# Expert slots of a decoder layer summed on chip from one-hot products, with another order of the group norm

## The chip, the core and the metric

The kernel runs on one core of a Trainium2 chip. That core has five engines, each with its own queue: TensorE (PE in the profile; its weight loads are PEld), VectorE (DVE), ScalarE (ACT), GpSimd (POOL) and SyncE (SP), which here only issues DMAs. The time is the device time of one launch in microseconds. The kernel before took 1218.32 us as the median of three runs (1217.48 to 1219.59).

## The reference

One decoder layer over x of shape 4 x 1024 x 256, three blocks, each added to x after a layer norm:

1. a linear attention with 16 heads of 16 channels: five mixed streams (w, k, v, r, g), a decay, scores below and above the diagonal, then a group norm over each head of the result (that is where the group norm of this case stands), a gate and the output product W_o;
2. a cross attention over 154 context rows;
3. a mixture of 8 experts, each token going to two of them. Its core, cut:

```python
idx1, idx2 = the two best experts of each token; g1, g2 = their gates, normalised
loc1 = cumsum(mask1) - mask1                       # place in the expert, first choices
loc2 = cumsum(mask2) - mask2 + sum(mask1)          # second choices come behind them
keep = loc < C                                     # C = 1024 places in an expert
disp[idx * C + loc] += tokens * keep               # 8 x 1024 rows of 256
eo = gelu(disp @ w_gate) @ w_down                  # per expert, 256 -> 1024 -> 256
out = g1 * keep1 * eo[f1] + g2 * keep2 * eo[f2]
```

So for every place (slot) of every expert the kernel needs the row number of its token and that token's gate, and all of that depends on data.

## The kernel before

The program has two blocks, each with its own instruction streams; a barrier of all engines stands between them. `attention` does the first two thirds of the layer, and the routing, in four batches of 1024 tokens (8 tiles of 128). `experts` then does the 8 experts one after another.

**Order of work.** Every engine runs its own hand-written program in order, and semaphores tie them. PSUM is dealt out by two lists: three units of 1024 columns, taken in turn by the steps of `unit_order()`, and two banks of 512 columns, by `bank_order()`. A step may start when the step three places (or two) earlier in its list has been drained. A step moved in a list changes what its neighbours wait for.

**The head of a batch.** TensorE makes the mixed streams (line 505 mixes, line 429 multiplies). In the part that the change touches it does, in order: the key stream, the mixing for g (which waits until VectorE has drained a unit of the keys, lines 1107 and 1108), the streams r and g. VectorE scales each mixing (line 1069) and GpSimd adds x to the v and g mixes (line 1307, `mix`); the g stream waits for the second of these.

**The score loop.** 16 steps n (two channel halves c of 8 tiles). At each, TensorE makes the scores of step n (line 597) and the values of step n-2 (lines 616 to 626), ScalarE copies the scores out (line 888), VectorE chooses by the diagonal (line 1159). Into the second half is woven the group norm of the first half, by `NORM_AFTER`: squares (ScalarE, 870), `var0` (TensorE, 634), square root (ScalarE, 895), reciprocal (VectorE, 1163), `rs0`, which spreads the factors over channels (TensorE, 640), then the three VectorE operations of `gated` (1131, 1133, 1135). The second half of the channels goes in two halves of tokens: `var1a`, `rs1a`, `var1b`, `rs1b`, on half of the partitions and 256 columns each (876 and 1141). `output` (674) multiplies by W_o; its unit `o0` covers tokens 0 to 511, `o1` the others, and VectorE adds them to x (1150, `residual`). Layer norm, cross attention and the second layer norm follow, then the routing.

**The routing.** From the logits VectorE finds each token's two experts, its place in each (`pre`, counts by matmuls) and its gates, and from these `slot_u`, a cell number. GpSimd stores the pair (row number, gate) of each of the 2 x 8 tiles into `table` in device memory by 16 indirect DMAs (line 1300): those of batches 0 to 2 during the next batch's head, between `mix` for v and `mix` for g; those of batch 3 at the very end of the block, where it also waits for all of them to land.

**The experts.** For each expert GpSimd gathers its 8 x 128 cells from `table` (1415), VectorE turns them into row numbers, gates and destinations (`look_up`, `prepare`, lines 1543 to 1554), GpSimd gathers the 8 x 128 token rows (1420). TensorE transposes them (1469), ScalarE and VectorE split rows and weights into a high and a low part (1511, 1517, 1518; 1559, 1564, 1568), and TensorE does the two products three times over (1449 to 1451, 1459 to 1461) with gelu between (1525, 1526, 1592). GpSimd adds the results to `out` row by row (1433). The gathers of experts 0 and 1 stand ahead of everything in the block; those of expert e+2 run under expert e.

## Time and profile before

| | |
|---|---|
| three runs, median | 1218.32 us |
| the profiled execution | 1221.16 us |
| its span, first to last instruction | 1219.4 us |
| PE busy | 986.6 us, 81% of the span, mean granted clock 0.89 |
| DVE, ACT, POOL busy | 682.2, 507.8 and 416.2 us |
| indirect DMAs of 2-word cells | 64 stores (L1300, 79.7 us of POOL), 64 gathers (L1415, 67.1 us of POOL) |

The profiled execution is the yardstick of every duration; it took 2.84 us more than the median. The share of an engine is an average over stages with different limits: the four batches end near 772 us, and the experts' first product starts near 830 us.

### The profile page before, as it was taken

The numbers are of one execution on the slowest core, as the hardware profiler recorded it, in microseconds if no ns is written. First come the engines' busy times: TensorE is split into PE (matmuls) and PEld (weight loads), VectorE is DVE, ScalarE is ACT, GpSimd is POOL, SyncE is SP. The second block draws the span as 40 slices with busy tenths as digits, with TensorE's granted clock in tenths as the row PEclk, the third lists the DMA queues.
The fourth block names the chain that finished last, engine by engine and source line by source line (L and its number), as shares of the span: only waits on it lengthen the run. The fifth ranks groups of instructions, "written<-read, shape, count | busy, mean of one in ns | idle before, by whom it ended". The sixth has DMA issues, their size and how long they took to land. (4 is left out here: it accounts for less than half of the span.)

```text
span 1219.4 us, 20808 instructions
## 1 busy us (share of the span) xinstructions
PE 986.6 (81%) x8723; PEld 750.7 (62%) x8723; DVE 682.2 (56%) x1278; ACT 507.8 (42%) x662; POOL 416.2 (34%) x307
## 2 busy tenths in 40 slices
PE   4888787888787887877888876007999999999995
PEld 3445465635465535555535565005989989989985
DVE  5855568775668774568974564212434434444441
ACT  2256523148533147633247622014354354454450
POOL 2110011350011450011450010555778677677324
PEclk9887888799998787898888897558999999999998
DMA  6000011000021000010100002033245245145213
GB/s 210 1 1 2 2 61 50 21 1 3 2 61 67 4 1 3 2 61 32 39 1 2 2 22 70 1 91 109 54 94 135 42 102 134 41 105 130 27 18 35
DMA packets 48930, 55.92 MB, mean 46 GB/s; under 512 B 7633, under 2 KB 44486, under 8 KB 48710
## 3 DMA queue, kind: packets, MB, share of 16 engines
q1 hardware_dynamic: 32454, 37.67, 9.8%
q0 software_dynamic: 16384, 16.92, 8.3%
q8 instruction: 69, 1.13, 0.4%
q14 instruction: 23, 0.19, 0.1%
HBM read 36.49 MB, written 18.09 MB: 45 GB/s over the span
## 5 line engine op out<-in xcount | busy, mean ns | idle before, releaser
L1433 POOL DMA_INDIRECT out<-added,now_dest x64 | 133.7, 2089 | 69.1 <-DVE added L1575 53.2
L1459 PE MATMUL unit<-dn_hi,hid_hi 128*128 128x256 f32 x512 | 146.7, 286 | 0.0
L1461 PE MATMUL unit<-dn_hi,hid_lo 128*128 128x256 f32 x512 | 144.9, 283 | 0.0
L1460 PE MATMUL unit<-dn_lo,hid_hi 128*128 128x256 f32 x512 | 144.9, 283 | 0.0
L1592 DVE TENSOR_TENSOR hid_lo<-wide,hid_hi 128x1024 fp32r<-128x1024 f32 x64 | 78.3, 1225 | 106.0 <-ACT hid_hi L1526 106.0
L1525 ACT ACTIVATE wide<-unit 128x1024 f32<-128x1024 f32 x64 | 65.8, 1029 | 122.3 <-PE unit L1451 118.1
L1321 POOL MEMSET kf<- 128x1024 f32 x4 | 4.1, 1022 | 302.7 <-PE bank L626 302.7
L1449 PE MATMUL unit<-rows_hi,up_hi 128*128 128x512 f32 x256 | 101.0, 394 | 4.2 <-ACT hid_hi L1526 2.8
L429 PE MATMUL unit<-mixed,mat_t 128*128 128x512 f32 x192 | 95.8, 657 | 8.6 <-DVE kb L1108 4.4
L1450 PE MATMUL unit<-rows_lo,up_hi 128*128 128x512 f32 x256 | 100.7, 393 | 0.0
L1451 PE MATMUL unit<-rows_hi,up_lo 128*128 128x512 f32 x256 | 100.5, 393 | 0.0
L1460 PEld LDWEIGHTS unit<-dn_lo,hid_hi 128*128 128x128 f32 x512 | 98.3, 192 | 0.0
L1459 PEld LDWEIGHTS unit<-dn_hi,hid_hi 128*128 128x128 f32 x512 | 98.3, 192 | 0.0
L1461 PEld LDWEIGHTS unit<-dn_hi,hid_lo 128*128 128x128 f32 x512 | 98.3, 192 | 0.0
L1300 POOL DMA_INDIRECT table<-entry,slot_u x64 | 79.7, 1246 | 48.7 <-DVE slot_u L1036 30.4
L1291 POOL TENSOR_TENSOR rstd<-var,half_power 128x4 f32<-128x4 f32 x24 | 27.1, 1131 | 191.7 <-DVE var L971 191.7
L1415 POOL DMA_INDIRECT cell<-table,now_at x64 | 67.1, 1049 | 46.4 <-issue 17.4
L1420 POOL DMA_INDIRECT rows<-tokens,row x64 | 65.6, 1024 | 37.1 <-DVE row L1548 19.7
L429 PEld LDWEIGHTS unit<-mixed,mat_t 128*128 128x128 f32 x192 | 39.4, 211 | 61.6 <-issue 54.8
L1307 POOL TENSOR_TENSOR mixed<-mixed,xt 128x1024 f32<-128x1024 f32 x16 | 34.4, 2175 | 98.9 <-DVE mixed L1069 98.8
L1469 PE MATMUL bank<-cst,rows 128*128 128x128 f32 x128 | 20.1, 293 | 56.5 <-DMA rows<-tokens,row 56.5
L1526 ACT ACTIVATE hid_hi<-unit 128x1024 fp32r<-128x1024 f32 x64 | 65.3, 1020 | 0.0
(242 smaller groups left out, 2204.7 us busy)
## 6 DMA issues: line engine op xcount, KB each, us to landing
up_stage<-w_gate SPq DMA_DIRECT2D x8, 1024.0 KB, 5.8
dn_stage<-w_down SPq DMA_DIRECT2D x8, 1024.0 KB, 10.7
x_in<-x SPq DMA_DIRECT2D x4, 1024.0 KB, 5.3
out<-xb SPq DMA_DIRECT2D x4, 1024.0 KB, 4.5
tokens<-xn SPq DMA_DIRECT2D x4, 1024.0 KB, 4.5
decay<-mask SPq DMA_DIRECT2D x4, 616.0 KB, 4.2
q_wide<-mats SPq DMA_DIRECT2D x8, 256.0 KB, 6.5
out<-v_pad SPq DMA_DIRECT2D x1, 1024.0 KB, 7.4
```

The costliest lines, as they stand in the source:

```text
L429: mm = pe.matmul(o[:, a:z], lhs[c], rhs[c][:, a:z], start=c == 0, stop=c == len(lhs) - 1)
L1300: pool.indirect_dma_start(table, bass.IndirectOffsetOnAxis(slot_u[:, t, k:k + 1], 0), entry[:, t, k, :], None).then_inc(scattered, 16)
L1415: pool.indirect_dma_start(cell[:, t, :], None, table, bass.IndirectOffsetOnAxis(now_at[:, t:t + 1], 0)).then_inc(cell_loaded, 16)
L1433: pool.indirect_dma_start(out, bass.IndirectOffsetOnAxis(now_dest[k][:, t:t + 1], 0), added[k][:, t, :], None, compute_op=ALU.add).then_in ...
L1449: pe.matmul(o, lh, rh, start=i == 0, stop=False)
L1450: pe.matmul(o, lh, rl, start=False, stop=False)
L1451: mm = pe.matmul(o, ll, rh, start=False, stop=i == n - 1)
L1459: pe.matmul(o, hi, dn_hi[k][:, f, :], start=f == 0 and t == 0, stop=False, skip_group_check=True)
L1460: pe.matmul(o, hi, dn_lo[k][:, f, :], start=False, stop=False, skip_group_check=True)
L1461: return pe.matmul(o, lo, dn_hi[k][:, f, :], start=False, stop=f == NF - 1, skip_group_check=True)
L1525: act.activation(wide[f % 2][:], unit[f % 2][:], ACT.Gelu).then_inc(gelu_ready, 1)
L1592: dve.tensor_tensor(hid_lo[:, f, :], wide[f % 2][:], hid_hi[:, f, :], ALU.subtract).then_inc(hid_ready, 1)
```

## The change

`table` goes. A slot number is split into a tile and a lane: lane = place mod 128, tile = 128-slot tile of the 64 (8 experts x 8 tiles). For each batch and choice k, and each of 8 token tiles, two one-hot arrays are built: `lane_hot` (128 tokens x 128 lanes, in the memory of `xn`) and `tile_hot` (128 tokens x 64 tiles, once times the row number and once times the gate, in the memory of `xb`). Their product over tokens, summed over token tiles in PSUM, is the wanted table, lane by tile (`expert_cells`, 16 matmuls of 128 x 128 x 128), and VectorE adds it to `cells` (`add_cells`). Second choices get their place counted from the end of the expert, so that no total is needed until the last batch; `experts_slots` then masks and makes `row`, `gate` and `dest` for all experts at once, and the gathers of cells, `look_up` and `prepare` go.

In batches 1 to 3 GpSimd builds the one-hot arrays of the batch before (48 instructions where the 16 stores were), and `cells` is a new step in the list of units behind the keys. For batch 3 VectorE and GpSimd share them at the end of the block.

The group norm: `rs0` and `rs1a` come one step later; each later half goes on all partitions and 128 columns; VectorE's operations are spread over the steps; ScalarE's table for the square root is loaded at step 8 by a dummy operation; the products with W_o are taken by channel half; and both `residual` follow the last `gated`.

```diff
-NORM_AFTER = {2: "var0", 4: "rs0", 6: "var1a", 8: "rs1a"}
+NORM_AFTER = {2: "var0", 5: "rs0", 6: "var1a", 9: "rs1a"}
...
+HEAD_UNIT_STEPS = ["mix20", "mix21", "dw0", "dw1", "v0", "v1", "mix30", "mix31", "k0", "k1"]
+LATER_HEAD_UNIT_STEPS = ["mix40", "mix41", "r0", "r1", "g0", "g1", "ktf0", "ktf1", "ktb0", "ktb1", "P"]
...
-        order += [(b, n) for n in HEAD_UNIT_STEPS + score_steps() + TAIL_UNIT_STEPS]
+        order += [(b, n) for n in HEAD_UNIT_STEPS] + [(b - 1, "cells") for _ in range(1) if b]
+        order += [(b, n) for n in LATER_HEAD_UNIT_STEPS + score_steps() + TAIL_UNIT_STEPS]
...
+            def expert_cells(b):
+
+                o = unit_is_free(pe, b, "cells")
+                for k in range(2):
+                    pe.wait_ge(lanes_hot, b * 2 + k + 1)
+                    pe.wait_ge(tiles_hot, b * 2 + k + 1)
+                    for t in range(NT):
+                        mm = pe.matmul(o[:, k * 2 * NS:(k + 1) * 2 * NS], lane_hot[:, t, k, :],
+                                       tile_hot[:, t, k].rearrange("p w s -> p (w s)"), start=t == 0, stop=t == NT - 1)
+                mm.then_inc(fills(b, "cells"), 1)
...
+                    expert_cells(b - 1)
                 mixing(b, G)
                 stream(b, R)
...
                 def half_norm(step, h):
 
                     o = bank_is_free(pe, b, step)
-                    what, ready = (variances, sq_ready) if step[0] == "v" else (spread, rs_ready)
-                    pe.wait_ge(ready, b * 3 + h + 2)
-                    what(o, (2 * h, 2 * h + 1)).then_inc(bank_fills(b, step), 1)
+                    if step[0] == "v":
+                        pe.wait_ge(sq_ready, b * 3 + h + 2)
+                        mm = variances(o, 512 * h, P)
+                    else:
+                        pe.wait_ge(rs_ready, b * 3 + h + 2)
+                        mm = spread(o, rs[:, h * P:(h + 1) * P], P)
+                    mm.then_inc(bank_fills(b, step), 1)
...
+                pe.wait_ge(yg_ready, b * 3 + 1)
+                output(0, 0)
+                half_norm("var1b", 1)
+                output(1, 0)
+                half_norm("rs1b", 1)
                 pe.wait_ge(yg_ready, b * 3 + 2)
-                output(0, 0)
                 output(0, 1).then_inc(fills(b, "o0"), 1)
-                half_norm("var1b", 1)
                 context(b)
-                output(1, 0)
-                key_or_value(b, "kx", "Wk")
-                half_norm("rs1b", 1)
-                key_or_value(b, "vx", "Wv")
                 pe.wait_ge(yg_ready, b * 3 + 3)
                 output(1, 1).then_inc(fills(b, "o1"), 1)
+                key_or_value(b, "kx", "Wk")
+                key_or_value(b, "vx", "Wv")
                 folded(b)
...
-                    act.activation(sd[rows, :], k[rows, 0:256], ACT.Sqrt, bias=eps[rows, :]).then_inc(bank_drains(b, step), 1)
+                    act.activation(sd[:, h * P:(h + 1) * P], k[:, 0:P], ACT.Sqrt, bias=eps[:]).then_inc(bank_drains(b, step), 1)
...
+                    if n == NT:
+                        act.activation(root[:], eps[:], ACT.Sqrt)
...
+                dve.scalar_tensor_tensor(lane[:], steps[:], -float(P), rank[:], ALU.mult, ALU.add)
+                dve.scalar_tensor_tensor(tile[:], steps[:], float(P), over[:], ALU.mult, ALU.add).then_inc(slots_ready, 1)
...
+                dve.drain()
+                dve.wait_ge(rows_stored, b * 32 + 48)
+                shape = [P, NT, P]
+                dve.tensor_tensor(lane_hot[:, :, k], cv["lane"].unsqueeze(1).broadcast_to(shape),
+                                  lane[:, :, k:k + 1].broadcast_to(shape), ALU.is_equal).then_inc(lanes_hot, 1)
...
+            def tiles_one_hot(b, k):
+
+                shape = [P, NT, NS]
+                dve.drain()
+                dve.tensor_tensor(tile_hot[:, :, k, 1], cv["tile"].unsqueeze(1).broadcast_to(shape),
+                                  tile[:, :, k:k + 1].broadcast_to(shape), ALU.is_equal)
+                dve.drain()
+                dve.tensor_tensor(tile_hot[:, :, k, 0], tile_hot[:, :, k, 1], token[:].unsqueeze(2).broadcast_to(shape), ALU.mult)
+                dve.drain()
+                dve.tensor_tensor(tile_hot[:, :, k, 1], tile_hot[:, :, k, 1],
+                                  share[:, :, k:k + 1].broadcast_to(shape), ALU.mult).then_inc(tiles_hot, 1)
...
+            def add_cells(b):
+
+                u = unit_is_full(dve, b, "cells")
+                dve.tensor_tensor(cells[:].rearrange("p k w s -> p (k w s)"), cells[:].rearrange("p k w s -> p (k w s)"),
+                                  u[:, 0:4 * NS], ALU.add).then_inc(drains(b, "cells"), 1)
...
+                    dve.tensor_tensor(last[:, 1, w], last[:, 1, w], not_first[:], ALU.mult)
+                dve.drain()
+                dve.tensor_tensor(row[:], last[:, 0, 0], last[:, 1, 0], ALU.add)
+                dve.tensor_tensor(gate[:], last[:, 0, 1], last[:, 1, 1], ALU.add)
+                dve.tensor_tensor(nobody[:], nobody[:], last[:, 0, 0], ALU.add)
+                dve.drain()
+                dve.tensor_tensor(dest[:], nobody[:], last[:, 1, 0], ALU.add)
...
+                if b:
+                    add_cells(b - 1)
                 scale(b, G)
...
+                def reciprocals(h):
+                    return dve.reciprocal(rs[:, h * P:(h + 1) * P], sd[:, h * P:(h + 1) * P])
+
+                def half_factors(h):
+                    bank_is_drained(dve, b, ("var1a", "var1b")[h])
+                    reciprocals(h).then_inc(rs_ready, 1)
...
                         unit_is_drained(dve, b, "var0")
-                        dve.reciprocal(rs, sd).then_inc(rs_ready, 1)
+                        reciprocals(0)
                     if n == NT + 4:
+                        reciprocals(1).then_inc(rs_ready, 1)
+                    if n == NT + 5:
                         u = unit_is_full(dve, b, "rs0")
-                        gated(0, slice(0, S), u[:], drains(b, "rs0"))
+                        normalized(0, slice(0, S), u[:], drains(b, "rs0"))
+                    if n == NT + 6:
+                        dve.drain()
+                        affine(0, slice(0, S))
                     if n == NT + 7:
+                        dve.drain()
                         half_factors(0)
+                        gated(0, slice(0, S))
                 half_gated(0)
-
-
                 half_factors(1)
-                dve.wait_ge(rows_stored, b * 32 + 32)
+                half_gated(1)
+                dve.wait_ge(rows_stored, b * 32 + 16)
                 residual(0)
...
                 if not more:
+                    for k in range(2):
+                        if k == 0:
+                            lanes_one_hot(b, k)
+                        tiles_one_hot(b, k)
                     experts_slots()
...
+            def lanes_one_hot(b, k):
+
+                pool.wait_ge(slots_ready, b + 1)
+                pool.wait_ge(rows_stored, b * 32 + 48)
+                for t in range(NT):
+                    i = pool.tensor_scalar(lane_hot[:, t, k], cv["lane"], lane[:, t, k:k + 1], None, ALU.is_equal)
+                i.then_inc(lanes_hot, 1)
+
+            def tiles_one_hot(b, k):
+
+                for t in range(NT):
+                    pool.tensor_scalar(tile_hot[:, t, k, 0], cv["tile"], tile[:, t, k:k + 1], token[:, t:t + 1],
+                                       ALU.is_equal, ALU.mult)
+                    i = pool.tensor_scalar(tile_hot[:, t, k, 1], cv["tile"], tile[:, t, k:k + 1], share[:, t, k:k + 1],
+                                           ALU.is_equal, ALU.mult)
+                i.then_inc(tiles_hot, 1)
 
...
                 if b:
-                    routed(b)
-                    for i in range(2 * NT):
-                        scatter(i)
+                    for k in range(2):
+                        lanes_one_hot(b - 1, k)
+                        tiles_one_hot(b - 1, k)
                 mix(b, G)
...
-                    routed(b + 1)
-                    for i in range(2 * NT):
-                        scatter(i)
-
-                    pool.wait_ge(scattered, B * 16 * 2 * NT)
-                    pool.sem_inc(route_free, 1)
+                    lanes_one_hot(b, 1)
...
-                pool.wait_ge(at_ready, e + 1)
-                pool.sem_inc(pool_waited, 1)
-                for t in range(CT):
-                    pool.indirect_dma_start(cell[:, t, :], None, table,
-                                            bass.IndirectOffsetOnAxis(now_at[:, t:t + 1], 0)).then_inc(cell_loaded, 16)
-                pool.wait_ge(row_ready, e + 1)
-                pool.sem_inc(pool_waited, 1)
+                if e >= 2:
+                    for j in range(2):
+                        pool.wait_ge(rt_drained[j], e * 2 - 1)
                 for t in range(CT):
                     pool.indirect_dma_start(rows[k][:, t, :], None, tokens,
-                                            bass.IndirectOffsetOnAxis(row[k][:, t:t + 1], 0)).then_inc(rows_loaded[t // 2], 16)
+                                            bass.IndirectOffsetOnAxis(row[:, e, t:t + 1], 0)).then_inc(rows_loaded[k][t // 2], 16)
...
-                if fetches:
-                    look_up(e + 2)
...
-                if fetches:
-                    prepare(e + 2, k)
```

GpSimd from the layer norms of one batch to the end of the next batch's head. Before (`table` is the cells' table, `mixed` the two mixes):

```order
L1291 TENSOR_TENSOR rstd<-var,half_power 128x4 x6
L1307 TENSOR_TENSOR mixed<-mixed,xt 128x2x512 x2
L1300 DMA table<-entry,slot_u 24576x2 x16
L1307 TENSOR_TENSOR mixed<-mixed,xt 128x2x512 x2
L1321 MEMSET kf 128x8x128
```

And with the change (`xn` is `lane_hot`, `xb` is `tile_hot`; the pair L1378, L1380 stands eight times, and the whole group of lanes and pairs twice):

```order
L1365 TENSOR_TENSOR rstd<-var,half_power 128x4 x6
L1388 TENSOR_TENSOR mixed<-mixed,xt 128x2x512 x2
L1372 TENSOR_SCALAR xn<-cst,lane 128x128 x8
L1378 TENSOR_SCALAR xb<-cst,tile,token 128x64
L1380 TENSOR_SCALAR xb<-cst,tile,share 128x64
...
L1388 TENSOR_TENSOR mixed<-mixed,xt 128x2x512 x2
L1399 MEMSET kf 128x8x128
```

In place of 16 indirect stores stand 48 small operations, in front of the same mix for g.

TensorE in that head, from the mixing for r to the first transposes. Before:

```order
L505 MATMUL unit<-t,w 128x256 x8
L429 MATMUL unit<-mixed,mat_t 128x512 x8
L505 MATMUL unit<-t,w 128x256 x8
L429 MATMUL unit<-mixed,mat_t 128x512 x16
L567 MATMUL unit<-cst,kf 128x128 x16
```

With the change (L509 and L433 are the old L505 and L429):

```order
L509 MATMUL unit<-t,w 128x256 x8
L433 MATMUL unit<-mixed,mat_t 128x512 x8
L538 MATMUL unit<-xb,xn 128x128 x16
L509 MATMUL unit<-t,w 128x256 x8
L433 MATMUL unit<-mixed,mat_t 128x512 x16
L584 MATMUL unit<-cst,kf 128x128 x16
```

The 16 products of the cells stand between the keys and the mixing for g.

TensorE from the last two steps of values to the cross attention. Before (L640 is `rs1a`, then `rs1b`; L634 is `var1b`; L674 is `output`):

```order
L640 MATMUL bank<-dx,cst 128x256 x2
L616 MATMUL bank<-qf,dx 32x128 x4
L626 MATMUL bank<-mixed,v_pad 32x128 x4
L626 MATMUL bank<-scores,v_pad 32x128 x4
L674 MATMUL unit<-mat_t,mixed 128x256 x8
L634 MATMUL bank<-xt,cst 32x256 x2
...
L674 MATMUL unit<-mat_t,mixed 128x256 x4
L429 MATMUL unit<-qf,mat_t 128x154 x4
L640 MATMUL bank<-dx,cst 128x256 x2
L429 MATMUL unit<-qf,mat_t 128x154 x4
L674 MATMUL unit<-mat_t,mixed 128x256 x4
```

With the change (L657, L651 and L695 are the same three):

```order
L633 MATMUL bank<-qf,dx 32x128 x4
L643 MATMUL bank<-mixed,v_pad 32x128 x4
L643 MATMUL bank<-scores,v_pad 32x128 x4
L657 MATMUL bank<-dx,cst 128x128 x4
L695 MATMUL unit<-mat_t,mixed 128x256 x4
L651 MATMUL bank<-xt,cst 32x128 x4
L695 MATMUL unit<-mat_t,mixed 128x256 x4
L657 MATMUL bank<-dx,cst 128x128 x4
L695 MATMUL unit<-mat_t,mixed 128x256 x4
...
L695 MATMUL unit<-mat_t,mixed 128x256 x4
L433 MATMUL unit<-qf,mat_t 128x154 x8
```

`rs1a` has moved behind the last values, the first channel half of both products stands beside the norm of the second, and the cross attention's keys and values have moved behind the last product.

## Rows read from the trace of the kernel before

**Rows 1.** Stretches of the span: us, busy (count) of each engine, clock, DMA, GB/s

```profile
772.00:799.00 27.00, 0.00 (x0) 0.00 (x0) 1.25 (x8) 0.00 (x0) 15.40 (x16) 0.50 0.02 1
799.00:830.00 31.00, 4.62 (x17) 3.05 (x18) 8.06 (x13) 7.00 (x7) 18.02 (x16) 0.50 0.38 114
847.00:1206.00 359.00, 359.00 (x2365) 330.53 (x2364) 156.12 (x215) 157.69 (x164) 234.35 (x163) 1.00 0.37 78
```

**Rows 2.** Timeline, 772 to 847 us: start, length, engine, line, operation [idle before, releaser]

```profile
772.57 1.04 POOL L1300 DMA_INDIRECT table<-entry,slot_u  x1 [19.19 <-DVE slot_u L1036]
...
791.59 0.95 POOL L1300 DMA_INDIRECT table<-entry,slot_u  x1 [0.30 <-issue]
799.17 0.37 SPq L1396 DMA_DIRECT2D up_stage<-w_gate  x1
...
800.58 0.98 POOL L1415 DMA_INDIRECT cell<-table,now_at  x1 [8.03 <-DVE now_at L1543]
...
807.23 1.90 ACT L1517 CAST up_hi<-up_stage 128x2048 fp32r<-128x2048 f32 x1 [42.94 <-DMA dn_stage<-w_down]
...
811.72 0.17 DVE L1548 CAST row<-cell 128x8 uint32<-128x8 f32 x1 [11.97 <-DMA cell<-table,now_at]
...
812.68 2.85 POOL L1420 DMA_INDIRECT rows<-tokens,row  x1 [2.38 <-DVE row L1548]
814.64 2.28 DVE L1568 TENSOR_TENSOR dn_lo<-dn_stage,dn_hi 128x2048 fp32r<-128x2048 f32 x1
...
829.84 0.77 PE L1449 MATMUL unit<-rows_hi,up_hi 128*128 128x512 f32 x1 [1.45 <-issue]
...
846.20 0.50 PE L1449 MATMUL unit<-rows_hi,up_hi 128*128 128x512 f32 x1 [2.78 <-ACT hid_hi L1526]
```

**Rows 3.** Timeline of the third batch's group norm

```profile
502.63 1.28 ACT L895 ACT_TABLE_LOAD   x1
...
504.45 1.23 PE L597 MATMUL unit<-decay,kb 32*128 32x256 f32 x8 [2.68 <-ACT dx L895]
...
508.51 3.07 PE L640 MATMUL unit<-dx,cst 128*128 128x256 f32 x8
...
522.55 1.10 PE L640 MATMUL bank<-dx,cst 128*128 128x256 f32 x4 [2.21 <-DVE dx L1141]
...
530.67 1.75 DVE L1141 RECIPROCAL dx<-dx 64x256 f32<-64x256 f32 x1 [4.88 <-ACT dx L876]
...
537.39 1.99 PE L674 MATMUL unit<-mat_t,mixed 128*128 128x256 f32 x8 [1.14 <-DVE mixed L1135]
...
545.18 1.09 PE L442 MATMUL bank<-cst,xn 128*128 128x128 f32 x8
```

**Rows 4.** Timeline of the third batch's head, DVE, POOL and PE

```profile
410.82 2.06 DVE L1008 TENSOR_TENSOR entry<-et,esum 128x16 f32<-128x16 f32 x1
...
415.56 0.18 DVE L1036 TENSOR_TENSOR slot_u<-slot,away 128x16 uint32<-128x16 f32 x1
...
419.15 2.21 POOL L1300 DMA_INDIRECT table<-entry,slot_u  x1 [0.30 <-issue]
...
437.67 1.15 PE L505 MATMUL unit<-t,w 32*128 32x256 f32 x16 [2.36 <-DVE kb L1108]
...
439.94 16.91 PE L429 MATMUL unit<-mixed,mat_t 128*128 128x512 f32 x32 [1.12 <-DVE kb L1108]
...
441.45 0.96 POOL L1300 DMA_INDIRECT table<-entry,slot_u  x1 [0.30 <-issue]
```

**Rows 5.** One stretch of that head, columns as in rows 1

```profile
440.00:444.00 4.00, 4.00 (x5) 1.76 (x6) 2.42 (x4) 0.00 (x0) 3.49 (x3) 0.50 0.02 1
```

**Rows 6.** Groups of POOL: count | busy, mean ns | idle before

```profile
L1291 POOL TENSOR_TENSOR rstd<-var,half_power 128x4 f32<-128x4 f32 x24 | 27.1, 1131 | 191.7 <-DVE var L971 191.7
...
L1283 POOL TENSOR_SCALAR lower<-lower 128x128 int32<-128x128 int32 x1 | 0.6, 553 | 0.1
L1281 POOL IOTA lower<- 128x128 int32 x1 | 0.2, 230 | 0.0
```

206 lines of the change are left out of this document (82 added, 124 removed).

## The prediction, made before the changed kernel ran

> **What bounds the kernel now.** I read the table of stretches first, then the chain of waits, then the timelines where that chain leaves TensorE. In the expert stage TensorE works for all of 847 to 1206, 359.00 of 359.00 us [rows 1]; the change leaves its products as they are, so nothing can be won there. What can move is the hole in front: from 772 to 799 TensorE does nothing and GpSimd issues 16 stores; from 799 to 830 TensorE works 4.62 of 31 us [rows 1]. The other place is the four batches, where TensorE, ScalarE and VectorE wait for each other in turn; what lies on that chain counts four times (three times for what only batches 1 to 3 do).
>
> **The change part by part.** All is summed on the profiled execution, 1221.16 us (its span is 1219.4); the median of the runs shown is 2.84 lower.
>
> *The stores of the last batch go.* They run from 772.57 to 792.54, the program waits for them to land, and the next block's first instruction stands at 799.17, 6.6 us after the last issue [rows 2]. Landing and change of block share these 6.6; I let 5 stay. In place of the stores, from slots known at about 772: VectorE makes one array of lanes (1024 elements) and six operations on tiles (512 each). At 2.28 us for 2048 elements from two operands [rows 2] that is 1.1 + 6 x 0.57 = 4.6. GpSimd makes 8 one-hots beside it, and the two may hold each other up, so I take 8 us until the last array. TensorE's first 8 products run under that, the second 8 count: a product of 256 columns shows as two rows and took 3.07 / 4 at the low clock [rows 3], one of 128 takes half, so 8 take 3.1. Adding the cells and four short dependent steps take about 1.7. So VectorE is done near 785 and SP starts near 790: -9 us. Bounds: -12.5 (4.6 in place of 8) and -4 (13 in place of 8).
>
> *The gathers of cells go.* Before, the first begins at 800.58, the row numbers are there at 811.72, the row gathers begin at 812.68 and the first product runs at 829.84 [rows 2]. Now the row gathers can begin where the cells did, 12.1 us earlier. Late next are the weights: ScalarE has them at 807.23, 8.1 us after SP asked, and then two copies of 1.90 before it may copy rows; VectorE's two remainders of 2.28 follow [rows 2], then the turns of transposing and splitting. I come to the first product 20 us after SP's start in place of 30.7: -10.7. Bounds: -12.1, and -8 if weights and rows, which now load together, slow each other by 2.7.
>
> *Expert 1's look-up goes.* TensorE waits 2.78 at 846.20 [rows 2], because VectorE was still at `prepare` for expert 1 and its split came late: -2.8. The later look-ups run under a full TensorE and are worth nothing.
>
> *Group norm.* The same waits stand in all four batches; these are the third's [rows 3]. (a) Scores 12 wait 2.68 for the root, and a table load of 1.28 lies in that. The load moves to step 8, but ScalarE's copies pace the loop there, so most is paid earlier: 0.3 won. (b) `rs0` takes 3.07 in front of scores 13, behind a reciprocal and at the low clock; warm it would be 2 x 1.10. One step later its factors are ready, and VectorE's three operations no longer stand in one piece before the choosing: 1.3. (c) `rs1a` stops TensorE for 2.21 and takes 1.10, in front of the last values; now the values go first: 3.3. With 0.4 found again in other waits, 4.5. (d) The tail. From 523.65, the end of `rs1a`, to 539.38, the end of the last product, pass 15.7 us. In the new order TensorE has there, beside the values, `rs1a` and `rs1b` of 1.1 each, four products of 1.99 and some 2.4 of small ones, 12.6 in all, and the waits for roots and reciprocals (half of 1.75, on 128 columns) lie under the product of the other half: 3. The keys and values of the cross attention move behind it, but VectorE's residuals and statistics are the longer way to the transposes at 545.18. Together 7.5 a batch, -30. Bounds: -9 (only the 2.21 of `rs1a`) and -40 (these waits and the cold part of `rs0` all gone, 10 a batch).
>
> *The one-hots in the heads of batches 1 to 3* are the cost. TensorE has 16 products more, 4.0 us warm (1.99 for four of twice the columns [rows 3]). They fall where it waits anyway, 2.36 and 1.12 us [rows 4], if the arrays are there. GpSimd starts when the slots are known, at 415.74 [rows 4], and has 48 operations to make, of c us each. No row shows a float operation of that kind and size. The nearest are an integer comparison of 128 x 128 at 0.553, an iota of that size at 0.230 and a power of four elements at 1.131 [rows 6]. And GpSimd and VectorE hold each other up: in that stretch one store took 2.21, and a VectorE operation on 16 elements took 2.06 while GpSimd was mixing [rows 4]. Over the 16 stores the loss was 6.4 us (415.74 to 442.41 [rows 4], less 16 times the step of 1.27 in the quiet last batch [rows 2]). So GpSimd is done at 415.7 + 48c + 6.4. TensorE then has the second half of the products and the mixing, some 5 us with part of it cold, before stream r, which stood at 439.94 [rows 4]. About 2 come back, since stream r then ran at half clock (0.50 in 440 to 444 [rows 5]), and that cold start would fall into the cells. At c = 0.23 GpSimd is done at 433 and the keys' drain sets the pace as before: 0, or 1 won by the clock. At 0.553 it is done at 448.6: +11.7. At 1.131: +39.5. I take 0.4, near the comparison but lower since two thirds of the operations have half its columns: done at 441.3, +4.5 a batch, +13.5 in all.
>
> That sharing is a rule in the Trainium skill, Advanced Engine Details and Errata, VectorE Performance Modes: GpSimd and VectorE instructions on two ports block each other, as the second port is shared. The trace agrees, 2.06 us on 16 elements. The skill's GPSIMD Engine Reference, Engine selection, calls one-input work on GpSimd roughly line-rate; by that the 48 would take near 4 us, an estimate from that page, and the time would be the first rival's.
>
> Nothing is taken for the larger load of constants and one more memset at the start, where the store that clears `table` goes.
>
> The sum: -9 - 10.7 - 2.8 - 30 + 13.5 = -39. That is 1182 for a profiled execution and 1179 for the median.
>
> **The rivals.**
> *The one-hots are early* (c up to 0.3). For it: the iota's 0.230 and the small tiles. Against: the mutual blocking. Head 0: 1218.3 - 52.5 = 1166. 28%.
> *They are late* (c of 0.48 to 0.67). For it: the only comparison in the trace, 0.553. Against: that one is on integers, and stands alone. Head +11.7: 1201. 15%.
> *They set the pace outright, and the kernel is slower than before.* The place is TensorE's wait in `expert_cells`; behind it stand VectorE's g scaling, GpSimd's mix and streams r and g. The price is 48c a batch. It decides from where three heads cost the 52.5 won elsewhere, 17.5 each: 48c = 17.5 + 2 - 5 + 439.94 - 415.74 - 6.4, c = 0.67. For it: an operation on four elements takes 1.131, so GpSimd can have a high floor. Against: that is a power, and the iota shows no such floor. At 1.131 the time is 1284; just past the point, some 1225. 4%.
> *The group norm returns little*: the waits come back one step later (the table load, the choosing), and 2.2 a batch remain. For it: ScalarE paces the loop. Against: no such wait can stand in the new order of the products. -9 in place of -30: 1200. 12%.
> The forecast, 1179: 41%.
>
> **How the numbers follow.** The forecast's own range is 1171 to 1188. The early case has 1166, with a little below it; the late case and the small group norm reach 1201, with some above. 1162 to 1205 leaves out the slower case and the corners, about 2 in 10. A measurement of this kernel can tell 0.2% from no change, 1215.9 to 1220.8; little lies there: 2%. Slower 4%, faster 94%.
>
> **What would show it.** In the changed profile: SP's first weight load 18 us after VectorE's slots in place of 27; the experts' first product 20 us after that load; no wait of 2.8 in expert 1; the stretch from scores 12 to the middle transposes, 40.7 us in the third batch, shorter by 7 to 8; and TensorE's wait in front of the second half of the cells, ending near 433 (first rival), 441 (forecast) or 448 on the old clock. The forecast is wrong if that wait costs a head over 17 us, or if TensorE's clock falls in new places of the score loop.

## The result, and the profile after

The changed kernel takes 1198.3 us (median of 4 runs, 1195.09 to 1199.28), the kernel before 1217.9 beside it. The ratio is 0.9843 with an interval of 0.9805 to 0.988: faster, by 1.6%. The time lies inside the range that was given, but the gain is half of the 39 us that were forecast.

The profiled execution took 1198.04 us, with a span of 1196.2 in place of 1219.4. The table, in us, cuts both spans at the same events: the starts of ScalarE's first and last copy into `scores` in a batch, the end of the second residual, the end of the last operation on the slots, SP's first weight load, TensorE's first product of the experts.

| Piece | before | after | difference | forecast |
|---|---|---|---|---|
| to the first score, batch 0 | 98.28 | 99.55 | +1.3 | 0 |
| 4 score loops | 189.46 | 175.06 | -14.4 | with the next row -30 |
| 4 times last score to second residual | 91.39 | 63.22 | -28.2 | |
| 4 times second residual to the slots | 234.61 | 236.68 | +2.1 | 0 |
| 3 heads, slots to the next first score | 158.03 | 205.75 | +47.7 | +13.5 |
| last slots to SP's first weights | 27.40 | 11.72 | -15.7 | -9 |
| SP's first weights to the first product | 30.67 | 20.06 | -10.6 | -10.7 |
| first product to the end | 389.56 | 384.16 | -5.4 | -2.8 |
| sum | 1219.4 | 1196.2 | -23.2 | -39 |

No gain falls short of the forecast by more than 0.1. One cost, the three heads, is 3.5 times as large.

The table of stretches shows the end of the attention and the experts; columns as in [rows 1], which these three answer.

```profile
780.26:791.98 11.72, 5.75 (x32) 5.59 (x32) 7.99 (x20) 0.00 (x0) 6.96 (x8) 0.66 0.01 1
791.98:812.04 20.06, 4.12 (x16) 3.03 (x17) 7.07 (x6) 6.64 (x7) 15.33 (x14) 0.57 0.64 216
812.04:1183.00 370.96, 370.96 (x2404) 340.09 (x2405) 154.43 (x168) 165.03 (x171) 161.09 (x113) 1.00 0.36 78
```

The hole of 27 and 31 us in front of the experts is now 11.7 and 20.1. TensorE is full from the first product on, without the wait of 2.78 in the second expert. The timeline of the same place, beside [rows 2]:

```profile
780.09 0.17 DVE L1061 SCALAR_TENSOR_TENSOR tile<-steps,over 128x16 f32<-128x16 f32 x1
...
791.36 0.23 DVE L1112 TENSOR_TENSOR dest<-nobody,cells 128x64 uint32<-128x64 f32 x1
791.98 0.37 SPq L1457 DMA_DIRECT2D up_stage<-w_gate  x1
792.76 1.24 POOL L1477 DMA_INDIRECT rows<-tokens,row  x1 [5.43 <-POOLq L168]
...
812.04 0.77 PE L1506 MATMUL unit<-rows_hi,up_hi 128*128 128x512 f32 x1 [1.44 <-DVE rows_lo L1602]
```

VectorE ends at 791.59 and SP begins 0.4 us later; the row gathers begin 0.8 us after SP, where the gathers of cells had begun 1.4 after it.

The third batch's group norm, in the timeline of ScalarE and TensorE, beside [rows 3]:

```profile
499.21 1.28 ACT L915 ACT_TABLE_LOAD   x1
...
509.70 0.71 PE L614 MATMUL unit<-decay,kb 32*128 32x256 f32 x8 [1.27 <-ACT dx L920]
...
514.60 1.96 PE L657 MATMUL unit<-dx,cst 128*128 128x256 f32 x8 [0.21 <-DVE dx L1188]
...
524.08 1.13 PE L657 MATMUL bank<-dx,cst 128*128 128x128 f32 x8 [0.47 <-DVE dx L1188]
...
541.34 1.09 PE L446 MATMUL bank<-cst,xn 128*128 128x128 f32 x8
```

The waits of 2.68 and 2.21 are down to 1.27 and 0.47, `rs0` takes 1.96 in place of 3.07, and from scores 12 to the middle transposes pass 31.6 us in place of 40.7.

The third batch's head, which is the second of the three, on VectorE, GpSimd and TensorE, beside [rows 4], and two rows of the table of stretches:

```profile
408.99 0.17 DVE L1061 SCALAR_TENSOR_TENSOR tile<-steps,over 128x16 f32<-128x16 f32 x1
...
433.62 3.42 PE L538 MATMUL unit<-xb,xn 128*128 128x128 f32 x16 [4.49 <-POOL xb L1380]
447.10 3.12 PE L538 MATMUL unit<-xb,xn 128*128 128x128 f32 x13 [10.06 <-POOL xb L1380]
451.61 14.00 PE L433 MATMUL unit<-mixed,mat_t 128*128 128x512 f32 x32
```

```profile
409.26:433.46 24.20, 17.34 (x68) 10.36 (x68) 23.96 (x23) 11.44 (x10) 24.20 (x25) 0.99 0.00 0
433.46:446.96 13.50, 3.42 (x16) 3.26 (x16) 0.22 (x1) 0.00 (x0) 13.50 (x25) 0.63 0.00 0
```

TensorE waits 4.49 us for the first choice's one-hots and 10.06 for the second's, which end 37.8 us behind the slots: at 453.5 on the old clock, where the prediction had named 433, 441 and 448. GpSimd, the fifth number of a row, is busy throughout: 24 operations take 24.20 us beside a busy VectorE, and the other 24 take 13.50 beside an idle one (each row counts one more that only touches its edge). Over the whole span the page charges the three heads with 41.6 us of waiting for GpSimd:

```profile
L538 PE MATMUL unit<-xb,xn 128*128 128x128 f32 x128 | 26.4, 393 | 49.9 <-POOL xb L1380 41.6
```

### The profile page after: what moved, and what is told of

It is laid out like the page before. It is cut to its first block and busy times, and to the rows that moved or that the text cites. A ratio compares the mean times of both kernels' runs of the same rounds, so it can differ in the third digit from the quotient of the medians.

```text
span 1196.2 us, 21150 instructions
## 1 busy us (share of the span) xinstructions
PE 990.5 (83%) x8915; PEld 768.2 (64%) x8915; DVE 677.9 (57%) x1228; ACT 507.3 (42%) x666; POOL 370.7 (31%) x331
## 5 line engine op out<-in xcount | busy, mean ns | idle before, releaser
L1490 POOL DMA_INDIRECT out<-added,dest x64 | 111.4, 1741 | 168.0 <-DVE added L1618 155.1
L433 PE MATMUL unit<-mixed,mat_t 128*128 128x512 f32 x192 | 87.9, 613 | 4.1 <-DVE mixed L1125 2.4
L1477 POOL DMA_INDIRECT rows<-tokens,row x64 | 69.2, 1081 | 53.9 <-DMA out<-added,dest 30.8
L1618 DVE TENSOR_SCALAR added<-unit,gate 128x256 f32<-128x256 f32 x64 | 28.0, 479 | 98.0 <-PE unit L1518 98.0
L433 PEld LDWEIGHTS unit<-mixed,mat_t 128*128 128x128 f32 x192 | 36.6, 195 | 51.9 <-issue 46.8
L538 PE MATMUL unit<-xb,xn 128*128 128x128 f32 x128 | 26.4, 393 | 49.9 <-POOL xb L1380 41.6
L911 ACT COPY scores<-unit 128x1024 f32<-128x1024 f32 x64 | 65.2, 1018 | 0.2 <-PE unit L614 0.2
```

Of the source, the lines that this page charges most:

```text
L433: mm = pe.matmul(o[:, a:z], lhs[c], rhs[c][:, a:z], start=c == 0, stop=c == len(lhs) - 1)
L1477: pool.indirect_dma_start(rows[k][:, t, :], None, tokens, bass.IndirectOffsetOnAxis(row[:, e, t:t + 1], 0)).then_inc(rows_loaded[k][t // 2 ...
L1490: pool.indirect_dma_start(out, bass.IndirectOffsetOnAxis(dest[:, e, t:t + 1], 0), added[k][:, t, :], None, compute_op=ALU.add).then_inc(su ...
```

## The experiments

The theory after the comparison, which the experiments test: the gains came, and the heads ate two thirds of them, because GpSimd's 48 operations cost 0.56 us each and are stopped by VectorE. Its rivals: TensorE's 16 products and their low clock are the price; or the two parts of the change act on each other, so that neither price can be read off this trace. Several kernels were timed once only, which is said beside them; their pieces tell more than their whole time.

### The two parts alone

`norm_alone` is the kernel before with the new group norm:

```diff
-NORM_AFTER = {2: "var0", 4: "rs0", 6: "var1a", 8: "rs1a"}
+NORM_AFTER = {2: "var0", 5: "rs0", 6: "var1a", 9: "rs1a"}
...
+                    if n == NT:
+                        act.activation(root[:], eps[:], ACT.Sqrt)
```

> The kernel before with the new group norm order alone (order of the steps, halves on 128 partitions, early Sqrt load); the table in DRAM stays. Theory (the miss lies in the heads alone, and the two parts of the change add up): the changed kernel's score loops and tails are shorter by 14.4 and 28.2 us over four batches, so 1218 - 43 = 1175 us, 1170 to 1180. Rival (part of those 43 us belongs to the table's going, by the clock or by work that no longer collides): only the forecast's 30 us, 1188.

Measured: 1185.39 us, ratio 0.9722 (0.9645 to 0.9798). Both numbers missed, with the time between them, and the interval is too wide to choose. The pieces of the profile choose: the loops give 11.1 us and the stretches behind them 28.2, so the group norm alone is worth 39.3 there, more than the forecast's 30. The 3.3 that the loops lack against the changed kernel go with TensorE's clock: 1.9 of them in the first eight steps, the rest behind step 8 of the second and fourth batch, where the granted clock was 0.93 and the changed kernel had 1.00.

`table_alone` is the changed kernel with the group norm of before (the same lines, undone).

> The changed kernel with the old group norm order; the one-hot products in place of the table stay. Theory (the parts add up): the stores, the gathers of cells and the start of expert 1 give 15.7 + 10.6 + 5.4, the heads of batches 1 to 3 take 47.7 and some 3 are lost to the clock, 1218 - 31.7 + 50.7 = 1237 us, slower than before, 1230 to 1243. Rival (the heads are so long only because the new group norm order brings VectorE's work forward against GpSimd's): the heads take the forecast's 13.5, 1200.

Measured: 1233.73 us, ratio 1.0122 (1.0043 to 1.0201): **the table's part by itself makes the kernel slower**, by 0.4 to 2.0%, and the time lies in the theory's range. The heads take 207.70 us, 49.7 more than before, with the old group norm too; TensorE's waits in the second of them:

```profile
453.58 3.75 PE L537 MATMUL unit<-xb,xn 128*128 128x128 f32 x16 [4.49 <-POOL xb L1361]
467.06 3.75 PE L537 MATMUL unit<-xb,xn 128*128 128x128 f32 x16 [9.73 <-POOL xb L1361]
```

The parts do not act on each other there, and that rival falls.

### Products without their one-hots

`few_hots` leaves 42 of 48 operations of a head out, so its output lacks what they make:

```diff
-                for t in range(NT):
+                for t in range(NT if b == B - 1 else 1):
                     i = pool.tensor_scalar(lane_hot[:, t, k], ...
...
-                for t in range(NT):
+                for t in range(1):
                     pool.tensor_scalar(tile_hot[:, t, k, 0], ...
```

> The changed kernel, but in the heads of batches 1 to 3 GpSimd makes 6 one-hots in place of 48 (the others are left out, so the sums of cells of these batches are set apart and all expert rows are sent to the spare rows); TensorE's 16 products and VectorE's addition stay. Theory (the price of the heads is GpSimd's 48 operations): slots to first score about 51 to 53 us as before the change in place of 68.6, 1198 - 47.7 + 4 = 1154, 1148 to 1160. Rival (16 float products at a low clock, their place in TensorE's order and the addition are most of it): at least half of the 47.7 stays, 1174 or more.

Measured: 1143.79 us, ratio 0.9383 (0.9317 to 0.9449), below the range of the theory. The heads take 51.80, 53.03 and 51.75 us, as before the change; they give 49 of the 55 us by which the span is shorter than the changed kernel's. TensorE in the second:

```profile
411.03 3.73 PE L539 MATMUL unit<-xb,xn 128*128 128x128 f32 x32
415.81 1.15 PE L510 MATMUL unit<-t,w 32*128 32x256 f32 x16 [1.04 <-DVE kb L1166]
```

The 16 products take 3.73 us, and TensorE then still waits 1.04 for the keys' drain. They stand wholly in a wait that was there anyway. So the price of the heads is GpSimd's operations.

### What one operation costs, and what stops it

`hots_after_keys` lets GpSimd begin when VectorE has nothing left to do:

```diff
                 if b:
+                    unit_is_drained(pool, b, "k1")
                     for k in range(2):
```

> The changed kernel, but GpSimd begins the 48 one-hots of a head only when VectorE has drained the second half of the keys, after which VectorE has nothing to do until the cells come. Theory (an operation costs about 0.56 us whether it has 128 columns or 64, and what the 48 took beyond 27 us were VectorE's operations on two SBUF operands or on none from PSUM, which stop GpSimd for their whole length): all 48 in 26.5 to 28.0 us, none over 0.7 us; the cells come 13.7 us later than in the changed kernel, 1198 + 3 x 13.7 = 1239 us. Rival (the first ones of a head are slow for another reason, their first use or their 128 columns): again about 37.7 us for the 48, 1198 + 3 x 24.5 = 1271.

Measured: 1235.4 us (one run), near the theory's 1239. The stretch of the 48 operations in the second head, and TensorE's wait behind it:

```profile
447.31:474.40 27.09, 3.75 (x16) 3.48 (x16) 0.00 (x0) 0.00 (x0) 27.06 (x48) 0.50 0.00 0
```

```profile
474.51 3.40 PE L538 MATMUL unit<-xb,xn 128*128 128x128 f32 x16 [9.76 <-POOL xb L1380]
```

VectorE is at 0.00, and 48 operations take 27.06 us, 0.564 each, none over 0.7, in all three heads: as the theory said. By the timeline of GpSimd the columns hardly count:

```profile
460.80 4.67 POOL L1372 TENSOR_SCALAR xn<-cst,lane 128x128 f32<-128x128 f32 x8
465.43 0.61 POOL L1378 TENSOR_SCALAR xb<-cst,tile,token 128x64 f32<-128x64 f32 x1
465.99 0.61 POOL L1380 TENSOR_SCALAR xb<-cst,tile,share 128x64 f32<-128x64 f32 x1
```

From start to start, 8 operations on 128 columns take 4.63 us, 0.58 each, and one on 64 columns 0.56. What the first 24 took beyond that in the changed kernel, 10.7 us, came with VectorE's work. Single operations of GpSimd there, beside VectorE's:

```profile
426.62 0.57 POOL L1380 TENSOR_SCALAR xb<-cst,tile,share 128x64 f32<-128x64 f32 x1
427.18 2.42 POOL L1378 TENSOR_SCALAR xb<-cst,tile,token 128x64 f32<-128x64 f32 x1
429.58 0.57 POOL L1380 TENSOR_SCALAR xb<-cst,tile,share 128x64 f32<-128x64 f32 x1
```

```profile
426.79 2.36 DVE L1140 TENSOR_TENSOR mixed<-mixed,xt 128x2048 f32<-128x2048 f32 x1
429.07 1.21 DVE L1163 TENSOR_TENSOR kf<-unit,kf 128x1024 f32<-128x1024 f32 x1
```

The one that began beside a sum of two SBUF operands took 2.42 us, that sum's own length. Beside a product with one operand in PSUM (`unit`) the next took 0.57 again. Seven of that head's first 24 are long, 1.81 to 2.90 us: two beside VectorE's scans, two beside its sums of two SBUF operands, and three beside its `TENSOR_SCALAR` operations on a single SBUF operand, as these two rows show:

```profile
421.99 2.44 POOL L1378 TENSOR_SCALAR xb<-cst,tile,token 128x64 f32<-128x64 f32 x1
```

```profile
422.82 1.25 DVE L1157 TENSOR_SCALAR qb<-qb 128x2048 f32<-128x2048 f32 x1
```

So it is not the second SBUF operand alone that does it. `two_kinds` puts both kinds beside GpSimd on purpose:

```diff
+                        for _ in range(8):
+                            dve.drain()
+                            dve.tensor_tensor(extra[:], u[:, 0:S // 2], xt[:, 0, 1:S // 2 + 1], ALU.mult)
...
+                    for _ in range(8):
+                        dve.drain()
+                        dve.tensor_tensor(extra[:], xt[:, 1, 1:S // 2 + 1], xt[:, 0, 1:S // 2 + 1], ALU.mult)
```

> The changed kernel, but GpSimd begins a head's 48 one-hots when VectorE has drained the first half of the keys, and VectorE then does 8 more products of 512 columns that read one operand from PSUM, drains the second half of the keys, and does 8 products of 512 columns on two SBUF operands (all into a buffer that nothing reads). Theory (only VectorE's operations without an operand in PSUM stop GpSimd): 13.5 us for 24 operations with VectorE at work on PSUM, no operation over 0.7 us there; the 8 products on SBUF, some 5.5 us, cost 3.8 to 5.5 us, so all 48 in 31 to 32.6 us, and the long ones lie under those 8. Rival (any work of VectorE slows GpSimd, at the loss of the changed kernel's first 24, 10.7 us for 15.0 us of VectorE): some 13.4 us of VectorE's work cost 9.5, 36.5 us, and long ones lie under both kinds.

Measured: 1234.42 us (one run). The stretch with PSUM operands, the stretch with SBUF operands, and GpSimd at the border between them (455.09):

```profile
447.75:453.79 6.04, 0.00 (x0) 0.00 (x0) 5.45 (x10) 0.00 (x0) 6.04 (x12) 0.61 0.00 0
455.09:461.41 6.32, 0.00 (x0) 0.00 (x0) 5.79 (x8) 0.00 (x0) 6.32 (x9) 0.50 0.01 1
```

```profile
454.69 0.58 POOL L1386 TENSOR_SCALAR xb<-cst,tile,token 128x64 f32<-128x64 f32 x1
455.24 1.00 POOL L1388 TENSOR_SCALAR xb<-cst,tile,share 128x64 f32<-128x64 f32 x1
456.22 0.82 POOL L1386 TENSOR_SCALAR xb<-cst,tile,token 128x64 f32<-128x64 f32 x1
```

The kind is as the theory said: no long operation under PSUM, 0.82 to 1.00 each under SBUF. The amount is not: all 48 took 29.2 us (446.73 to 475.90), 2.1 more than alone, where the theory had 31 to 32.6 and the rival 36.5. GpSimd kept step with VectorE there: their operations both start 0.80 us apart, so each of GpSimd's lost 0.24 us and not the 0.73 of the product beside it. VectorE's busy time alone does not give the loss.

### Another place for the same work

`late_cells` keeps every operation and moves some: GpSimd's second 24 behind the mix for g, TensorE's products behind P, and VectorE's addition behind the state.

```diff
-                    for k in range(2):
-                        lanes_one_hot(b - 1, k)
-                        tiles_one_hot(b - 1, k)
+                    lanes_one_hot(b - 1, 0)
+                    tiles_one_hot(b - 1, 0)
                 mix(b, G)
+                if b:
+                    lanes_one_hot(b - 1, 1)
+                    tiles_one_hot(b - 1, 1)
...
                 mm.then_inc(fills(b, "P"), 1)
+                if b:
+                    expert_cells(b - 1)
```

> The changed kernel with the same operations in another order: GpSimd makes the 24 one-hots of the first choice, then mixes stream g, then makes the other 24; TensorE's products of the cells stand behind the product P, where it waits 2.1 to 2.6 us for the state, and VectorE adds the cells behind the state. Theory (only the place and GpSimd's time made the heads dear): the first 24 are ready near the keys' drain, the others lie under streams r and g, the 16 products of some 3.4 us cost 1 to 2 a batch: 1198 - 47.7 + 6 = 1156, 1150 to 1163. Rival (GpSimd's operations hold up VectorE wherever they stand, and the products count in full behind P): 7 us a batch stay, 1172.

Measured: 1159.2 us, ratio 0.9523 (0.9451 to 0.9595), with heads of 56.01, 56.23 and 59.23. The time is as the theory had it, and it beats both kernels: against the kernel before, the changed one has 0.9843. The second 24 operations, in the second head:

```profile
426.24:439.82 13.58, 12.86 (x50) 7.09 (x49) 6.93 (x6) 8.13 (x8) 13.57 (x25) 1.00 0.00 1
```

They take 13.6 us, as beside an idle VectorE, although VectorE is busy for 6.9 of it: its operations there read `unit`. Each head is still 3.2 to 7.5 us above `few_hots`. Two attempts at that:

```diff
                 for i, d in enumerate("fb"):
+                    if b and i:
+                        expert_cells(b - 1)
```

> The kernel late_cells with the 16 products of the cells in the middle of the products P (between the forward and the backward half, where TensorE waits some 2.0 us for ScalarE's copies of the keys) in place of behind them. Theory (late_cells lost its 3 to 4 us a batch to the products, which count in full behind P): about 2 us a batch less, 1159 - 6 = 1153 us, and heads of 54 in place of 56 to 59. Rival (the first choice of slots is not the cause, GpSimd's work of the second choice is: it holds up what TensorE waits for in P): no change, 1159, or a longer wait in P.

Measured: 1161.41 us, ratio 0.9513 (0.9467 to 0.956): no gain. The heads fell by 0.7 on average, not by 2; other costs came in place of the old one. TensorE at the first scores of the second head:

```profile
452.82 0.71 PE L614 MATMUL unit<-q_wide,kb 32*128 32x256 f32 x8 [1.37 <-issue]
...
455.32 0.71 PE L614 MATMUL unit<-q_wide,kb 32*128 32x256 f32 x8 [1.35 <-DVE cells L1086]
```

The second of them waits until VectorE has added the cells, which stands behind the state: the products hold one of three PSUM units. And stream r, no longer preceded by the products, starts at the low clock: streams r and g take 15.6 us in `late_cells` and 16.7 here. So `split_cells` leaves the first choice's 8 products at the old place, puts the others into P, and adds them ahead of the state:

```diff
+                if b:
+                    add_cells(b - 1, 1)
                 u = unit_is_full(dve, b, "P")
```

> The changed kernel with the cells in two steps: the 8 products of the first choice stay between the key stream and the mixing of stream g, those of the second choice stand in the middle of the products P, and VectorE adds the latter before it turns P into the state; GpSimd's order is that of late_cells. Theory (late_cells and cells_in_p left 4 us a head, because TensorE, idle where the products had stood, began stream r at the low clock, 16.7 in place of 14.1 us for the streams, and because the unit of the cells stayed taken until behind the state): streams r and g in about 14 us, heads of 53 to 54, the time 1148 to 1153 us. Rival (the first choice's one-hots come too late there, some 24.4 us behind the slots, and push the mixing of stream g back by as much as the clock gives): heads of 56, 1159 as in late_cells.

Measured: 1154.68 us, ratio 0.9479 (0.9412 to 0.9546), heads of 56.06, 56.33 and 55.86. The rival had the heads right; the time lies between the two, and its interval holds both:

```profile
419.80 3.46 PE L538 MATMUL unit<-xb,xn 128*128 128x128 f32 x16 [4.49 <-POOL xb L1386]
...
424.27 1.13 PE L434 MATMUL unit<-mixed,mat_t 128*128 128x512 f32 x2
424.80 13.47 PE L434 MATMUL unit<-mixed,mat_t 128*128 128x512 f32 x31
```

Streams r and g are back at 14.0 us, but the first choice's one-hots end 24.3 us behind the slots and TensorE waits 4.49 for them. The three orders lie within each other's intervals; which of them is best is not settled. All are about 3% below the changed kernel.

### The steps of the group norm

Three kernels undo one step each in the changed kernel: no early square root; `rs0` back behind step 4 (with its factors a step earlier); `rs1a` back in front of the last values.

```diff
-                    if n == NT:
-                        act.activation(root[:], eps[:], ACT.Sqrt)
```

> The changed kernel without the early square root that brings its table to ScalarE at step 8 of the score loop. Theory (the load at step 8 costs 0.95 us there, and what the wait for the root at step 11 loses is 2.35): a score loop longer by 1.3 to 1.5 us, 43.8 on average to 45.2, the time 1198 + 5 to 6. Rival (the prediction's term: most is paid earlier, 0.3): 44.1, 1199.

Measured: 1199.06 us (one run); loops of 44.5 us on average in place of 43.8, between the two. The loops' starts differ by the clock, so the steps themselves tell more: from the copy of step 8 to that of step 13 pass 16.04 us in the changed kernel, and 16.51, 17.74, 17.90 and 17.82 here, 1.45 more on average. The first two of these four:

```profile
123.12:139.63 16.51, 11.75 (x240) 7.41 (x232) 8.90 (x12) 12.82 (x16) 0.00 (x0) 1.00 0.01 2
313.75:331.49 17.74, 13.06 (x240) 8.06 (x232) 9.13 (x12) 12.82 (x15) 0.00 (x0) 0.90 0.01 2
```

At a granted clock of 1.00, which the changed kernel has in all four, the late load costs 0.47, near the rival's 0.3; the theory's size appears only where the clock fell as well. TensorE waits 2.68 us for the root in all four batches, in place of 1.27, and in one of them the clock held.

```diff
-NORM_AFTER = {2: "var0", 5: "rs0", 6: "var1a", 9: "rs1a"}
+NORM_AFTER = {2: "var0", 4: "rs0", 6: "var1a", 9: "rs1a"}
...
```

> The changed kernel with the spread rs0 back one step (after step 4 of the second half, in front of the scores of step 13), with both reciprocals and the normalizing one step earlier too. Theory (TensorE stands there for the reciprocals and then works at the low clock, which costs more than the spread itself): a score loop longer by 2 to 3 us a batch, 43.8 to 46.3, the time 1198 + 8 to 12. Rival (the prediction's term of 1.3): 45.1, 1203.

Measured: 1201.38 us (one run). From step 8 to the last copy pass 23.17 us in place of 22.92 in three batches, at a granted clock of 1.00, and 23.97 in the second, at 0.93. Theory and rival both fall: by itself the place of `rs0` is worth 0.25 a batch.

```diff
-NORM_AFTER = {2: "var0", 5: "rs0", 6: "var1a", 9: "rs1a"}
+NORM_AFTER = {2: "var0", 5: "rs0", 6: "var1a", 8: "rs1a"}
```

> The changed kernel with the spread rs1a back in front of the last values (after step 8 of the second half in place of step 9). Theory (TensorE stands there about 2.2 us for the reciprocal, now of 128 columns, so a little less, and the clock may fall behind it, as before the change in two of four tails): 1.5 to 3.3 us more from the last scores to the second residual, 15.8 to 18 on average, the time 1198 + 6 to 13. Rival (the shorter reciprocal is ready, and what the change won there came from the order of the output products): 15.8, 1198.

Measured: 1194.47 us, one run, and so no loss in the whole time; but from the last scores to the second residual pass 17.09, 18.37, 16.73 and 16.73 us, 1.4 more on average than in the changed kernel. That is not the rival's nothing, nor quite the theory's 1.5: it is 1.0 in three batches, at a granted clock of 1.00, and 2.7 in the second, where the clock fell. TensorE there:

```profile
335.68 1.13 PE L657 MATMUL bank<-dx,cst 128*128 128x128 f32 x8 [1.65 <-DVE dx L1188]
...
337.97 3.35 PE L695 MATMUL unit<-mat_t,mixed 128*128 128x256 f32 x8
```

After the wait of 1.65 the first product of the output takes 3.35 in place of 1.99.

## Why the prediction was wrong, point by point

**The heads: the step that failed.** The sum had GpSimd done at 415.7 + 48c + 6.4, with c = 0.4. `hots_after_keys` gives c = 0.564, which is 7.9 us a head more. The argument for 0.4, that two thirds of the operations have half the columns, is wrong: 0.56 and 0.58 us for 64 and 128 columns. The loss beside VectorE was 10.7 in place of 6.4, another 4.3: it had been read off 16 stores, and why those lost less no run shows. Together 4.5 + 7.9 + 4.3 = 16.7 a head; 15.9 were measured. The two microseconds that were to come back from the clock did, and 0.9 more: streams r and g took 14.00 in place of 16.91.

So the rival "they are late" happened, whose c of 0.48 to 0.67 held the measured one; its 11.7 a head lacked the same 4.3, and its time of 1201 came out near because its gains were short as well. The forecast had the better row at hand, the comparison at 0.553 [rows 6], and set it aside. The rival with the slower kernel had its point at 17.5 a head; 15.9 stayed below it, and the real gains elsewhere, 71 in place of 52.5, put the point at 23.7. `table_alone`, slower at 16.6 a head, lacks the group norm's gain. The prediction's own sign of being wrong, over 17 a head, was set too far out: at 15.9 the gain was already halved.

In the Trainium skill, SBUF — State Buffer, Who interferes with whom, an instruction of VectorE with two SBUF inputs contends with one of GpSimd that reads SBUF, one in a two-port mode contends as well, and one with at most one SBUF input outside those modes does not. The traces agree on the first and the last: 2.42 us beside the sum in SBUF, 0.57 beside the product with PSUM. Whether the `TENSOR_SCALAR` operations on one SBUF operand ran in a two-port mode no trace shows. The rule of the Trainium skill that the prediction named, GPSIMD Engine Reference, Engine selection, has one-input work on GpSimd roughly at line-rate, near 4 us for the 48 by the estimate there; the measurement is 27.06, and it decides: for operations this small the cost is one per instruction.

**The stores: -15.7 in place of -9, beyond the bound of -12.5.** "Landing and change of block share these 6.6; I let 5 stay" failed: 0.4 stayed. That leaves the wait for the landing for nearly all of the 6.6 [rows 2]; no run took that wait away by itself. VectorE needed 11.3 us from the slots, not 13.

**The gathers of cells: -10.6**, as said; from SP's weights to the first product pass 20.06 us.

**Expert 1's look-up: -5.4 in place of -2.8.** The wait of 2.78 is gone as said. The rest was not seen: the first 5 us of products ran at a granted clock of 0.66 in place of 0.50, worth some 0.8. Another 1.4 stand behind the last product: from its end to the end of the span pass 11.6 us in place of 13.0, and 11.4 to 11.6 in `table_alone`, `few_hots` and `late_cells`, but 13.1 in `norm_alone`, which keeps the table. What takes them is not shown, and 0.4 are left.

**The group norm: -42.6 in place of -30, beyond the bound of -40.** 39.3 of it `norm_alone` has too. What the sum mis-sized is TensorE's clock, of which it had only the cold part of `rs0`, in (b). From step 8 to the last copy, in the third batch of the kernel before, of `table_alone`, which has the same order there, and of the changed kernel:

```profile
492.47:519.00 26.53, 21.51 (x348) 13.82 (x340) 15.10 (x18) 17.68 (x21) 0.00 (x0) 0.87 0.01 2
520.71:544.36 23.65, 18.63 (x348) 12.06 (x340) 15.12 (x18) 17.69 (x22) 0.00 (x0) 1.00 0.01 2
498.18:521.10 22.92, 18.42 (x352) 12.04 (x344) 13.66 (x18) 17.78 (x22) 0.00 (x0) 1.00 0.01 2
```

At the same clock, 1.00, the new order is worth 0.7 us here, as the 0.47 of `no_preload` and the 0.25 of `rs0_earlier` together say; (a) and (b) had 1.6. The rest of the 3.6 is clock: the kernel before had 0.87, 0.93, 0.87 and 0.87 in its four batches, the changed kernel 1.00 in all. Of (c) and (d), 6.3 together, the third and fourth batch gave 5.9 each, with the clock at 1.00 before and after; 1.0 of that is the place of `rs1a`, by `rs1a_earlier`. The first two gave 8.1, because before the change TensorE fell to 1.2 GHz behind the same wait of 2.21 (a granted clock of 0.53 in the first batch) and the two products that follow took 6.27 (5.80 in the second) in place of the third batch's 3.72. So at one clock the new order gives some 0.7 + 5.9 a batch, 26 in four, near the forecast, and the other 16 are clock. With the new order up to there, nine kernels held 1.00 from step 8 on in 28 of 36 batches and never fell below 0.93; with the old one, two kernels held it in 1 of 8. So the order decides, but through which of its waits is not shown: `table_alone`'s third batch had the wait of 2.68 too, and its clock held.

The stretch and the products, in the first batch before the change:

```profile
152.00:158.00 6.00, 5.01 (x32) 3.70 (x27) 1.73 (x3) 1.21 (x2) 0.95 (x1) 0.53 0.40 108
```

```profile
153.96 6.27 PE L674 MATMUL unit<-mat_t,mixed 128*128 128x256 f32 x16 [0.99 <-DVE mixed L1135]
```

The prediction had taken the third batch for all four. How much else of the tail comes from the halves on 128 partitions and how much from the order was not tried.

**Nothing elsewhere: +3.3.** The ways from the second residual to the slots, +2.1, have the same work, and each moved with its granted clock: 58.7 us at 0.86 before and 62.9 at 0.81 after in the third batch, 63.0 at 0.78 and 59.7 at 0.86 in the second. The start, +1.3, is not the clock, 0.91 in both; in the other kernels with this start the first score comes at 97.9 to 100.7, so a single trace cannot tell it from none.

Two of the misses were large and of opposite sign: the heads by 34, the gains by 22. So it was luck that the time fell into the range; the amount did not hold.

## What to carry to other kernels

Count the instructions that you give GpSimd, not their elements, and look which of VectorE's operations run beside them: here those that read only SBUF made its operations longer, and those that read PSUM did not. Work that is taken off a queue and put on an engine that others wait for has to be placed where nobody waits: the same 48 operations cost 16 us a head in one place and 4.5 in another (`late_cells`), against the kernel before. When two changes come together, time each alone; here one was a loss that the other hid.

## What the runs showed of the hardware

- A comparison of GpSimd with a column of scalars took 0.56 us for 128x64 and 0.58 for 128x128: half the columns save 0.02, so nearly all of it is paid per instruction.
- The clock with which a score loop starts moves the time of unchanged code. In `late_cells` the first steps of the second batch took 2.33 us each, in the third of `cells_in_p` up to 3.69 (a row of the table of stretches for each):

```profile
277.00:286.00 9.00, 7.26 (x140) 4.85 (x143) 5.90 (x8) 7.29 (x9) 0.00 (x0) 1.00 0.02 5
```

```profile
454.90:463.90 9.00, 7.39 (x88) 4.58 (x88) 4.68 (x8) 5.30 (x7) 0.00 (x0) 0.62 0.01 2
```

The granted clock was 1.00 (2.4 GHz throughout) in the first and 0.62 in the second. The four loops of these two kernels, the same instructions in the same order, took 172.2 and 180.3 us. Differences of a few microseconds between such kernels are therefore not to be explained by the edit alone.
